# Grams by sample in fp32 on four column tiles instead of by four samples in split fp32r

### Which function is being tuned?

```python
e = jnp.stack([tbl_0[ids[:, 0]], ..., tbl_25[ids[:, 25]]], axis=1)      # 2048 x 26 x 128, fp32
combined = jnp.concatenate([e, r_dense_x[:, None, :]], axis=1)          # 2048 x 27 x 128
interact = jnp.einsum('bfd,bgd->bfg', combined, combined)               # one 27 x 27 Gram per sample
z = interact[:, _TRIU_I, _TRIU_J]                                       # 351 pairs
h = jnp.concatenate([z, r_dense_x], axis=1)                             # 479 wide
h = jnp.maximum(h @ W_top1 + b_top1, 0.0)                               # 479 -> 512
h = jnp.maximum(h @ W_top2 + b_top2, 0.0)                               # 512 -> 256
y = h @ W_top3                                                          # 256 -> 1
```

### Which lines change?

`embT` holds plain fp32. A gram is one fp32 matmul per sample, with 32 columns of weights and 27 moving columns, whose output goes to the partitions 32s to 32s+31 of one PSUM tile per 128 samples: 128 such matmuls for a tile where there were 32. ScalarE copies that tile to SBUF in one instruction, VectorE transposes it in place and copies the seven rectangles of pairs into `z`. The high and low products of a pick accumulate in one region of 256 columns. The low parts on VectorE are gone, and the three orders are rewritten.

```diff
-STEPS = 8
+STEPS = 2
...
 LAST = [
...
+    ("square", 1), ("pick", 0), ("ids", 1), ("onehot", 2), ("pick", 1), ("pairs", 1), ("turn", 0, 0), ("onehot", 3),
...
+    ("turn", 0, 3), ("pick", 7), ("layer", 4), ("turn", 0, 4), ("gram", 0, 0),
+    ("gram", 0, 1), ("layer", 5), ("square", 0), ("layer", 6), ("turn", 1, 0), ("turn", 1, 1),
+    ("pairs", 0), ("early", 0), ("early", 1), ("turn", 1, 2), ("early", 2), ("early", 3), ("turn", 1, 3), ("early", 4),
+    ("early", 5), ("early", 6), ("turn", 1, 4), ("gram", 1, 0), ("gram", 1, 1),
 ]
...
-        embT = sb("embT", [P, TPI, QUADS, 2, 4, FPAD], F32R)
+        embT = sb("embT", [P, TPI, QUADS, 4, FPAD])
...
-        grams = sb("grams", [P, 2, GCOLS, FPAD])
+        grams = sb("grams", [P, TPI, FEATS, FPAD])
...
-        gram_ps = [ctx.enter_context(nc.psum_tensor(f"gram_ps{k}", [P, 2, 512], F32)) for k in range(2)]
+        gram_ps = [ctx.enter_context(nc.psum_tensor(f"gram_ps{t}", [P, QUADS, FPAD], F32)) for t in range(TPI)]
...
                     for c in range(CHUNKS):
-                        mm = pe.matmul(group_ps[n % 2][:, r * NB:(r + 1) * NB], part[0:ROWS, k, c, :],
-                                       onehot[k % OH_BUFS][0:ROWS, c, :], start=(c == 0), stop=(c == CHUNKS - 1))
+                        mm = pe.matmul(group_ps[n % 2][:, 0:NB], part[0:ROWS, k, c, :], onehot[k % OH_BUFS][0:ROWS, c, :],
+                                       start=(r == 0 and c == 0), stop=(r == 1 and c == CHUNKS - 1))
...
-                for k in range(QPS):
-                    q = m * QPS + k
-                    products = gram_ps[n % 2][:, k // 2, (k % 2) * 8 * GSLOTS:(k % 2 + 1) * 8 * GSLOTS]
-                    mm = pe.matmul(products.rearrange("p (s r g) -> p r s g", s=4, r=2),
-                                   embT[:, t, q, HIGH].rearrange("d s f -> d (s f)"),
-                                   embT[:, t, q, :, :, 0:GSLOTS], start=True, stop=True)
+                for q in range(m * QPS, (m + 1) * QPS):
+                    for s in range(4):
+                        mm = pe.matmul(gram_ps[t][32 * s:32 * s + FPAD, q, 0:FEATS], embT[:, t, q, s, :],
+                                       embT[:, t, q, s, 0:FEATS], start=True, stop=True)
                 mm.then_inc(s_gram, 1)
...
-                for s in range(4 - GRAM_SHARES[n]):
-                    last = copy(gram_view(t, s, m), gram_block(n, s))
-                last.then_inc(s_gout, 1)
...
+                copy(grams[:, t], gram_ps[t].rearrange("p q x -> p x q")[:, 0:FEATS]).then_inc(s_gout, 1)
...
-            def low_part(i, order, t, g):
-
-                dve.wait_ge(s_out, i * NGROUPS + group(order, "turn", t, g) + 1)
-                nc.vector.tensor_tensor(turned_slots(t, g, LOW), turned_group(order, t, g), turned_slots(t, g, HIGH),
-                                        ALU.subtract).then_inc(s_low, 1)
...
-                for term in range(2):
-                    at = 0
-                    for blocks, step, f0, rows, g0, cols in pair_blocks():
...
+                at = 0
+                for blocks, step, f0, rows, g0, cols in pair_blocks():
+                    n = blocks * rows * cols
+                    last = copy(z[:, at:at + n].rearrange("p (n r c) -> p n r c", n=blocks, r=rows),
+                                pair_view(t, blocks, step, f0, rows, g0, cols))
+                    at += n
                 last.then_inc(s_z, 1)
```

More of the change, by code:

```diff
@@ L26 @@
 FPAD = 32
-GSLOTS = FEATS + 1
-GCOLS = 2 * GSLOTS - 2
-LOW0 = GSLOTS - 1
 D = 128
@@ L68 @@
     ("onehot", 7), ("pick", 6), ("dense", 0), ("turn", 0, 3), ("pick", 7), ("turn", 0, 4), ("gram", 0, 0),
[L69 to L72, removed]
+    ("gram", 0, 1), ("onehot", 0), ("square", 0), ("onehot", 1), ("turn", 1, 0), ("turn", 1, 1), ("turn", 1, 2),
@@ L73 @@
+    ("pairs", 0), ("turn", 1, 3), ("turn", 1, 4), ("gram", 1, 0), ("gram", 1, 1),
 ]
 ORDER = [
[L75 to L82, removed]
+    ("square", 1), ("pick", 0), ("ids", 1), ("onehot", 2), ("pick", 1), ("pairs", 1), ("turn", 0, 0), ("onehot", 3),
@@ new lines @@
+    ("pick", 2), ("layer", 0), ("dense", 0), ("turn", 0, 1), ("onehot", 4), ("pick", 3), ("layer", 1), ("onehot", 5),
+    ("pick", 4), ("layer", 2), ("turn", 0, 2), ("onehot", 6), ("pick", 5), ("layer", 3), ("onehot", 7), ("pick", 6),
+    ("ids", 0), ("turn", 0, 3), ("onehot", 0), ("pick", 7), ("layer", 4), ("turn", 0, 4), ("gram", 0, 0),
+    ("gram", 0, 1), ("layer", 5), ("square", 0), ("turn", 1, 0), ("turn", 1, 1), ("layer", 6), ("turn", 1, 2),
+    ("pairs", 0), ("onehot", 1), ("turn", 1, 3), ("turn", 1, 4), ("gram", 1, 0), ("gram", 1, 1),
@@ L83 @@
 ]
 LAST = [
[L85 to L92, removed]
-]
-GRAM_SHARES = [1, 2, 0, 2, 2, 2, 1, 1, 1, 2, 1, 0, 1, 2, 2, 2]
-NSHARES = sum(map(bool, GRAM_SHARES))
+    ("square", 1), ("pick", 0), ("ids", 1), ("onehot", 2), ("pick", 1), ("pairs", 1), ("turn", 0, 0), ("onehot", 3),
@@ L99, in banked @@
+    ("early", 5), ("early", 6), ("turn", 1, 4), ("gram", 1, 0), ("gram", 1, 1),
+]
 def banked(order):
     return [e for e in order if e[0] in ("pick", "turn")]
-def turns(order):
-    return [e for e in order if e[0] == "turn"]
 def group(order, *what):
@@ L124 @@
     assert len(banked(order)) == NGROUPS and NGROUPS % 2 == 0
-def shares_until(n):
-    return sum(map(bool, GRAM_SHARES[:n]))
 def pair_blocks():
@@ L175, in dlrm_tower @@
         emb = [sb(f"emb{t}", [P, NGA, D]) for t in range(TPI)]
-        HIGH, LOW = 0, 1
-        embT = sb("embT", [P, TPI, QUADS, 2, 4, FPAD], F32R)
+        embT = sb("embT", [P, TPI, QUADS, 4, FPAD])
         table_hi = sb("table_hi", [P, NP_, CHUNKS, D], F32R)
@@ L196, in dlrm_tower @@
         ident = sb("ident", [P, P])
+        stage = sb("stage", [P, 2 * CHUNKS * D])
         staged = [buf[0:ROWS, at:at + CHUNKS * D] for buf, size in (
-            (grams.rearrange("p r x f -> p (r x f)"), 2 * GCOLS * FPAD), (zT.rearrange("p c b -> p (c b)"), KC * NB),
+            (stage, 2 * CHUNKS * D), (grams.rearrange("p t x f -> p (t x f)"), TPI * FEATS * FPAD), (zT.rearrange("p c b -> p (c b)"), KC * NB),
             (h1T.rearrange("p c b -> p (c b)"), O1 * NB), (w1_sb.rearrange("p c n -> p (c n)"), KC * H1),
@@ L224, in dlrm_tower @@
         s_feat = sem("s_feat")
-        s_feat_high = sem("s_feat_high")
-        s_feat_low = sem("s_feat_low")
+        s_feat_in = sem("s_feat_in")
         s_dense = sem("s_dense")
@@ L231, in dlrm_tower @@
         s_out = sem("s_out")
-        s_low = sem("s_low")
         s_gram = sem("s_gram")
         s_gout = sem("s_gout")
-        s_gout_dve = sem("s_gout_dve")
         s_gramT = sem("s_gramT")
-        s_sum = sem("s_sum")
         s_z = sem("s_z")
@@ L311, in alongside @@
                 load_pids(i + 1, 0)
-                sp.wait_ge(s_feat_low, i + 1)
+                sp.wait_ge(s_feat_in, i + 1)
                 load_feat(i + 1)
@@ L370, in wait_bank @@
                     return
[L371 to L376, removed]
+                pe.wait_ge(s_out, i * NGROUPS + (n - 1))
             def pick(i, order, prev, k):
@@ L405, in gram_step @@
                     pe.wait_ge(s_out, i * NGROUPS + complete(banked(order), t))
-                    pe.wait_ge(s_low, i * NTURNS + complete(turns(order), t))
-                    pe.wait_ge(s_feat_low, i + 1)
-                    if not prev and t == 0:
+                    pe.wait_ge(s_feat_in, i + 1)
+                    if prev:
+                        pe.wait_ge(s_gout, i * TPI + (t + 1 - TPI))
+                    elif t == 0:
                         pe.wait_ge(s_pads, 1)
[L410 to L415, removed]
-                for k in range(QPS):
-                    q = m * QPS + k
-                    products = gram_ps[n % 2][:, k // 2, (k % 2) * 8 * GSLOTS:(k % 2 + 1) * 8 * GSLOTS]
-                    mm = pe.matmul(products.rearrange("p (s r g) -> p r s g", s=4, r=2),
-                                   embT[:, t, q, HIGH].rearrange("d s f -> d (s f)"),
-                                   embT[:, t, q, :, :, 0:GSLOTS], start=True, stop=True)
+                for q in range(m * QPS, (m + 1) * QPS):
+                    for s in range(4):
+                        mm = pe.matmul(gram_ps[t][32 * s:32 * s + FPAD, q, 0:FEATS], embT[:, t, q, s, :],
+                                       embT[:, t, q, s, 0:FEATS], start=True, stop=True)
                 mm.then_inc(s_gram, 1)
@@ L496, in _, with turned_slots @@
                 layer(ITERS, part, TILE, NB)
[L498 to L507, removed]
+        def turned_slots(t, g):
             slots = T_GROUPS[g]
-            return embT[:, t, :, part, :, slots[0]:slots[-1] + 1].rearrange("d q s f -> d s q f")
-        def feat_slot(part):
-            return embT[:, :, :, part, :, NGA].rearrange("d t q s -> d t s q")
+            return embT[:, t, :, :, slots[0]:slots[-1] + 1].rearrange("d q s f -> d s q f")
+        feat_slot = embT[:, :, :, :, NGA].rearrange("d t q s -> d t s q")
```

(98 more changed lines are left out.)

### What does the profiler show before the change?

One profiled execution on the slowest core, in us unless ns is written; L12 is line 12 of the kernel. 1 busy time (PEld: TensorE's weight loads), 2 busy tenths in 40 slices (PEclk: granted clock), 3 DMA queues, 4 the chain that ended last, 5 costly groups with the idle time before them and its releaser, 6 DMA issues.

```text
span 413.7 us, 7880 instructions
## 1 busy us (share of the span) xinstructions
PE 353.4 (85%) x2340; PEld 314.1 (76%) x2340; DVE 314.8 (76%) x1027; ACT 278.2 (67%) x593; POOL 284.0 (69%) x295
## 2 busy tenths in 40 slices
PE   0657786899989999898989998989989898999686
PEld 0646675898878887897789886888789777987575
DVE  5387577977898779886998789877989699655660
ACT  2465666667885597668866788559766887458632
POOL 6777777777777777777777777777777777770000
PEclk9988956899999999999999999999999999999689
DMA  6973283233224241323223141314232231220000
GB/s 201 267 174 97 68 226 90 52 116 103 65 52 116 53 115 52 97 69 103 67 55 114 51 115 51 115 51 115 58 81 85 58 109 52 52 63 15 1 1 2
DMA packets 19511, 35.45 MB, mean 86 GB/s; under 512 B 8789, under 2 KB 11357, under 8 KB 19492
## 3 DMA queue, kind: packets, MB, share of 16 engines
q0 software_dynamic: 9216, 18.89, 17.9%
q1 hardware_dynamic: 10276, 16.32, 13.1%
HBM read 35.18 MB, written 0.01 MB: 85 GB/s over the span
## 4 chain that ended last, share of the span: by engine, by line
PE 53%; ACT 16%; DVE 15%; issue 9%; DMA 4%; SPq 2%; DVEq 0%; ACTq 0%
PE group_ps L387 25%; PE mlp_ps L442 11%; PE gram_ps L419 10%; ACT embT L524 8%; ACT grams L524 5%; DVE grams L711 5%; PE group_ps L398 5%; DMA w_sb<-tbl 4%; DVE onehot L675 4%; DVE z L733 3%; DVE z L736 2%; ACT pids L530 2%; SPq L291 1%; DVE grams L719 1%; PE mlp_ps L430 1%
## 5 line engine op out<-in xcount | busy, mean ns | idle before, releaser
L353 POOL DMA_INDIRECT emb<-tbl,idx x288 | 282.1, 980 | 88.3 <-issue 86.8
L524 ACT ACTIVATE embT<-group_ps 128x512 fp32r<-128x512 f32 (+1 forms) x144 | 108.7, 798 | 75.4 <-PE group_ps L387 62.6
L524 ACT ACTIVATE grams<-gram_ps 32x216 f32<-32x216 f32 x336 | 114.2, 340 | 28.6 <-PE gram_ps L419 22.4
L675 DVE TENSOR_SCALAR onehot<-pids 125x256 fp32r<-125x256 f32 x512 | 118.7, 303 | 15.2 <-PE group_ps L387 10.2
L419 PE MATMUL gram_ps<-embT 128*128 128x224 f32 x512 | 91.4, 313 | 20.5 <-DVE grams L711 8.0
L387 PE MATMUL group_ps<-onehot,table_hi 125*128 125x256 f32 x512 | 80.1, 302 | 26.7 <-DVE table_lo L682 14.2
L419 PEld LDWEIGHTS gram_ps<-embT 128*128 128x128 f32 x512 | 72.8, 207 | 39.4 <-issue 13.4
L387 PEld LDWEIGHTS group_ps<-onehot,table_hi 125*128 125x128 f32 x512 | 69.5, 201 | 31.4 <-issue 17.1
L711 DVE COPY grams<-gram_ps 32x216 f32<-32x216 f32 x176 | 67.3, 385 | 16.4 <-PE gram_ps L419 12.6
L692 DVE TENSOR_TENSOR embT<-group_ps,embT 128x512 fp32r<-128x512 f32 (+1 forms) x80 | 48.8, 633 | 38.1 <-ACT embT L524 37.7
L387 PE MATMUL group_ps<-onehot,table_lo 125*128 125x256 f32 x512 | 74.6, 291 | 0.0
(11 more groups left out here) (30 smaller groups left out, 93.3 us busy)
## 6 DMA issues: line engine op xcount, KB each, us to landing
pids<-picked_ids SPq DMA_DIRECT2D x16, 512.0 KB, 3.9
emb<-tbl,idx POOLq DMA_INDIRECT x288, 2.6
grams<-tbl SPq DMA_DIRECT2D x3, 448.0 KB
w_sb<-tbl SPq DMA_DIRECT2D x3, 448.0 KB
feat<-dense_x SPq DMA_DIRECT2D x8, 128.0 KB
zT<-dense_x SPq DMA_DIRECT2D x8, 128.0 KB, 2.1
w_sb<-w_pairs SPq DMA_DIRECT2D x1, 512.0 KB
w_sb<-w SPq DMA_DIRECT2D x1, 512.0 KB
```

The costliest lines, as they stand in the source:

```text
L353: nc.gpsimd.indirect_dma_start(out=emb[t][:, n, :], out_offset=None, in_=tables[f], in_offset=bass.IndirectOffsetOnAxis(ap=idx[t][:, f:f + ...
L524: return nc.scalar.activation(o, x, ACT.Copy)
L675: last = nc.vector.tensor_scalar(onehot[k % OH_BUFS][0:ROWS, c, :], pidf[0:ROWS, k, :], float(c), None, ALU.is_equal)
```

### What were the times without the change?

| | |
|---|---|
| time, median of 3 | 417.3 us |
| profiled execution: time, span | 415.53 us, 413.7 us |
| mean granted TensorE clock | 0.955 |
| busy share: PE, PEld, DVE, ACT, POOL | 85%, 76%, 76%, 67%, 69% |
| PE, DVE, ACT busy in 200 to 250 us, of 50 us | 46.63, 42.94, 37.20 us |
| granted clock in 50 to 100, 100 to 375, 375 to 395 us | 0.80, 1.00, 0.76 |
| ACT copies of gram blocks (L524 `grams`) | 336, 340 ns each, 114.2 us |
| ACT copies of picks and turns (L524 `embT`) | 144, 798 ns each, 108.7 us |
| in 200 to 292 us, the ACT `embT` copies by shape | 128x512 851 ns, 128x256 411 ns |
| DVE copies of gram blocks (L711) | 176, 385 ns each, 67.3 us |
| DVE low parts of turns (L692) | 80, 633 ns each, 48.8 us |
| DVE transposes of grams (L719) | 16, 1978 ns each, 31.6 us |

### Did it help?

Slower: a run takes 0.71% more time than it did.

The changed kernel takes 420.9 us (median of 20 runs, 416.2 to 426.3) against 417.0 us before (20 runs, 415.3 to 418.4): slightly slower. Four of the 20 runs, of 423.3 us and more, count as slow runs; the other 16 have a median of 419.95 us, and the ratio of 1.0071, interval 1.0048 to 1.0095, is theirs. The forecast was 405 us.

The account below looks back on a forecast made before the run. The prediction took GpSimd's nearly unbroken gathers as the bound, with the gain only at the end: 14 us earlier last pairs, 2 us lost to the new order, against 417.0 us before, giving 405 us, range 396 to 450.

Parts of the forecast that it names:

- the gathers' pace was taken as fixed: GpSimd's gathers: 1.28 us each, 46.1 us an iteration of 36; most work taken from ScalarE and VectorE worth nothing before 372 us.
- The term for TensorE: New gram records on TensorE, 512 an iteration: 25 ns or less each likeliest; gathers keep the pace up to about 28 ns.
- The rival that the forecast named: TensorE's small gram records: load and matmul don't overlap, 55 ns each, 60 us an iteration, about 500 us; only slower overall: 0.41.
- The gain at the end: After the last gathers: only the second tile's grams are left, so last pairs start near 388.6 instead of 402.8, 14 us earlier.
- four terms: Last turn to last pairs: 256 gram records about 7 us, copy about 1.4, transpose 1.0, one round of pairs 0.9.

### Why was the prediction wrong?

**The cause.** The change was to end 14 us sooner, and it ended 0.7% later, because GpSimd's gathers, which set the pace of the kernel, were held by VectorE. The change replaces VectorE's adds of pairs by seven copies from SBUF to SBUF, and VectorE runs from these straight into eight or sixteen one-hot instructions; a gather that starts beside such a run may stand still until it is over, or nearly so. Eight gathers took 2.3 to 4.0 us in place of 0.95, 15.9 us of excess, and the last gather started at 385.5 us in place of 372.2. A VectorE that runs on without a gap is not enough: before the change sixteen one-hots followed a subtraction (the low part of a turn) without one, and the gather that began 0.19 us after the first of them took 0.94 us. With one wait after the copies, and nothing else changed, no gather was held, the last started at 373.0 us and the kernel took 408.45 us in place of 420.9. With the copies moved to ScalarE, and the same one-hots on VectorE, no gather was held either, and it took 408.33 us.

The timeline shows the hold by itself: where VectorE's one-hots follow the copies without idle time, one gather on GpSimd is up to four times as long as its neighbours (3.98 us against 0.94). The Trainium skill, "SBUF — State Buffer", section "Who interferes with whom", states that copies and tensor_scalar instructions of VectorE in a two-port mode and GpSimd exclude each other, and that the second to come is blocked until the first is finished. The trace agrees as far as the eight held gathers go (3.98 us beside copies and one-hots without a gap, 0.95 us after a gap of 0.13 us); but gathers run on beside one-hots that follow no such copies, mostly at 0.94 to 1.05 us, so here it takes copies and one-hots without a gap. In which mode VectorE's instructions ran, no row shows.

**The step that failed: the gathers' pace was taken as fixed.** The forecast read 1.28 us a gather from the kernel before, let only a slow TensorE delay it, and held that most of the work taken from VectorE and ScalarE is worth nothing before the last gather. It asked what their work costs in time, and not what VectorE's new instructions do to GpSimd: the last gather started 13.3 us later. Waits of the gathers for other engines stayed as small as before (1.2 us for TensorE in both); what grew was the gathers' own duration, 295.6 us in all in place of 282.1. A gather beside VectorE's adds of pairs had taken 1.97 us in the trace before as well, where the median is 0.945; the forecast used what the gathers waited for, and not how long the longest took. That 420.9 us lies within the range of 396 to 450 is luck: its upper part was meant for a TensorE that can't keep up, which is not what happened.

**The term for TensorE held.** Forecast was 25 ns or less a record of the small grams; measured are 14 ns (58.9 us for 4,096), 18 with the stalls among them. The rival that the forecast named, records of 55 ns with TensorE as the bound at about 500 us, did not come about. That column tiles overlap was an assumption, and a run agrees with it: with three quarters of the gram matmuls left out, so that one column tile of four is in use, a record takes 43 ns (43.6 us for 1,024). That kernel took 404.6 us, only about 4 us less than with all the grams and the wait, and TensorE waited 31.6 us for gathers to land.

**The gain at the end was there, and smaller than the sum.** From the last gather's start to the last pairs on TensorE it was 30.6 us before and 19.1 us after, 11.5 us less, where 14 were forecast. The forecast had the last turn out 5.9 us after the last gather's start, from a row that belongs to the turn before it; its copy really began 7.9 us after, and after the change it begins 10.7 us after, since the new order puts the layers of the other tile ahead of it. From there to the last pairs it took 8.4 us, less than the 10.5 forecast (whose four terms add up to 10.3): the last grams took 5.1 us with their stall, not 7, and ScalarE's copy of them 0.89 us, not 1.4. The forecast had scaled that copy from a mean of 851 ns that mixes two kinds: in the whole trace before, 64 copies of picks took 1.09 us each and 64 of turns 0.60. In these 8.4 us TensorE stands still for 2.4 us in the middle of the last grams, with no releaser in the trace. In the trace such stalls come only in the first three iterations and the last one, 14.4 us in all, and not in the later passes of the loop, where a tile's 256 records take 3.5 to 4.3 us; near the one of 2.4 us, packets of the instruction queue move. That the engine waits for instructions there is argued from this, not shown. Behind the last pairs 1.9 us were lost again: the chain's last layers took 12.8 us in place of 10.9, and 1.6 us of that lie in the 32 matmuls of the first layer, which took 5.43 us in place of 3.85. The rows of the stretches (us, then busy of PE, PEld, DVE, ACT, POOL, then the granted clock, the DMA share and GB/s) show what went with it, first of the changed kernel,

```profile
392.50:402.60 10.10, 5.55 (x278) 4.63 (x278) 0.00 (x0) 2.53 (x6) 0.00 (x0) 1.00 0.01 4
402.60:409.40 6.80, 4.24 (x18) 3.83 (x19) 1.85 (x8) 0.50 (x2) 0.00 (x0) 0.50 0.00 0
```

and then of the kernel before:

```profile
396.00:403.00 7.00, 5.36 (x44) 4.63 (x44) 5.67 (x19) 3.22 (x11) 0.00 (x0) 1.00 0.00 1
403.00:409.40 6.40, 5.11 (x42) 4.68 (x42) 0.00 (x0) 1.74 (x5) 0.00 (x0) 1.00 0.01 3
```

The granted clock is 0.50, the level of 1.2 GHz, after a stretch in which TensorE was busy for 5.6 of 10.1 us; before, it stayed at 1.00, after a stretch with the grams spread among the layers in which TensorE was busy for 5.4 of 7.0 us.

**The sum with the measured terms.** Gathers 13.3 us later, 11.5 us less up to the last pairs, 1.9 us more behind them: 3.7 us, the difference of the spans (417.4 and 413.7 us). With the hold taken away by the wait, the rest of the forecast's mechanism is borne out: 408.45 us, against 405 forecast.

**What stays open.** One-hots follow the pair copies fourteen times. Twice a gap of 0.07 or 0.32 us lay between, and no gather was held. Of the twelve runs without a gap the last eight, after 190 us, held a gather and the first four, before 162 us, did not: in those four a gather had begun 0.21 us before the one-hots; in the eight it had begun about 0.5 us before them or 0.1 to 0.25 us after. With three quarters of the gram matmuls left out, twelve runs without a gap held four gathers: three that had begun 0.2 to 0.3 us after the first one-hot and one 0.4 us before it; six runs in which a gather had begun 0.21 to 0.28 us before held none, but nor did one with a gather begun 0.47 us before. So the moment at which a gather starts bears on it, but does not settle it alone. What does, and why one-hots without copies ahead let gathers pass, was not tried out. The times of the changed kernel, without the four above 423 us, spread over 6.2 us and those of before over 3.0; this does not show the hold, as five runs with the wait spread over 5.9 us too.

### What carries over to other kernels?

When the bound is an engine that waits for nobody, look at the duration of its single instructions, the longest as well as the median, and ask what could lengthen them: here the copies that replaced VectorE's adds, straight ahead of its one-hots, held GpSimd, though VectorE had half the work of before. Where GpSimd issues gathers without a break and some of them grow long beside VectorE's copies and one-hots, try a wait between the two, or give the copies to ScalarE; here either was worth 11 to 12 us. And a gain that is forecast for the tail counts only if the tail begins as early as before.

### What did the runs show that was not expected?

- An added wait in VectorE's order, which left gaps of 0.03 to 0.57 us, was worth 11.5 us of the kernel's time (419.95 to 408.45 us).
- Sixteen one-hots take 3.31 us when no gather gets in and 3.56 to 3.72 us when gathers do: letting GpSimd in costs VectorE 0.25 to 0.4 us and saves GpSimd 3 us.
- An fp32 matmul record of 128x32 weights and 27 columns, each with a weight load of its own, costs TensorE 14 ns when four column tiles take turns, and 43 ns when only one is used.
- A ScalarE copy of 128x864 from PSUM to SBUF takes 892 ns. That of a turn, 128x512 into `embT`, took 605 ns as fp32r before and takes 599 ns as fp32 after the change, so the type shows no difference; the mean of 847 ns that the view gives for this shape before is of turns and picks together.
